# Sums of query squares in a grouped attention stage: float32 products of one column in place of two bfloat16 parts

## The diff under test

ScalarE now writes the high part of the query first and its square second, into a float32 tile that holds all four heads of the step. The conversion of the square to bfloat16 on ScalarE and the subtraction on VectorE are gone. TensorE takes the float32 squares as weights and one float32 column of ones as the moving operand: 16 products in a step in place of 32. VectorE's low part of the query now waits for the square too, and ScalarE waits, at the first head of a step, until the products of the step before have read the tile.

```diff
-        q_sq = sb("q_sq", [P, 2, 2 * ST, S], F32)
-        q_sq16 = [sb(f"q_sq{part}", [P, 2 * ST, H0, S], BF16) for part in range(2)]
-        ones16 = sb("ones16", [P, 1], BF16)
+        q_sq = sb("q_sq", [P, 2 * ST, H0, S], F32)
...
-            nc.gpsimd.memset(ones16[:], 1.0).then_inc(const_set, 1)
...
-                            for p in range(2):
-                                rows = q_sq16[p][:, 2 * t + par, 2 * pair:2 * pair + 2, :]
-                                last = nc.tensor.matmul(q_ss[:, at:at + 1], rows, ones16[:], start=(p == 0),
-                                                        stop=(p == 1))
+                            rows = q_sq[:, 2 * t + par, 2 * pair:2 * pair + 2, :]
+                            last = nc.tensor.matmul(q_ss[:, at:at + 1], rows, env.ones[:, 0:1], start=True, stop=True)
...
-            pe.wait_ge(const_set, 2)
...
-                if h >= 2:
-                    act.wait_ge(sq_ready, H0 * (n * per + k) + h - 1)
-                nc.scalar.activation(q_sq[:, h % 2], src, ACT.Square)
                 nc.scalar.activation(q[0][:, :, h, :], src, ACT.Copy).then_inc(act_out, 1)
-                act.wait_ge(act_out, 6 * (n * per + k) + 2 + h + 1)
-                nc.scalar.activation(q_sq16[0][:, :, h, :], q_sq[:, h % 2], ACT.Copy).then_inc(sq_high, 1)
+                if h == 0 and not (isinstance(n, int) and n == k == 0):
+                    act.wait_ge(ssq_ready, n * per + k)
+                nc.scalar.activation(q_sq[:, :, h, :], src, ACT.Square).then_inc(sq_ready, 1)
...
                 dve.wait_ge(act_out, 6 * (n * per + k) + 2 + h + 1)
+                dve.wait_ge(sq_ready, H0 * (n * per + k) + h + 1)
                 nc.vector.tensor_tensor(q[1][:, :, h, :], bank(k, QI + h)[:].rearrange("p (b s) -> p b s", s=S),
                                         q[0][:, :, h, :], ALU.subtract)\
                     .then_inc(free, 1)
-                dve.wait_ge(sq_high, H0 * (n * per + k) + h + 1)
-                nc.vector.tensor_tensor(q_sq16[1][:, :, h, :], q_sq[:, h % 2], q_sq16[0][:, :, h, :],
-                                        ALU.subtract).then_inc(sq_ready, 1)
```

More of the change, by code:

```diff
@@ L306, in attention0_phase @@
         kt_full, kt_high, kt_ready = map(sem, ("kt_full", "kt_high", "kt_ready"))
-        sq_high, sq_ready, ssq_ready, seq_ready, rq_ready = map(sem, ("sq_high", "sq", "ssq", "seq", "rq"))
+        sq_ready, ssq_ready, seq_ready, rq_ready = map(sem, ("sq", "ssq", "seq", "rq"))
         scores_ready, chain, shifted, exp_done, rden_ready, probs_ready = map(
```

## What the kernel has to compute

```python
def _rmsnorm(x, w):
    xf = x.astype(jnp.float32)
    var = jnp.mean(xf * xf, axis=-1, keepdims=True)
    return (xf * jax.lax.rsqrt(var + EPS)).astype(x.dtype) * w
q = (hidden_states @ Wq.T).reshape(bsz, q_len, H, HD).transpose(0, 2, 1, 3)
...
q = _rmsnorm(q, q_norm_w)
...
scores = jnp.einsum('bhqd,bhkd->bhqk', q, k) * scale
```

## Where the time went without the edit

| what | value |
|---|---|
| median time | 2949.58 us |
| profiled execution, its own time and its span | 2958.84 us, 2956.9 us |
| whole span: busy TensorE, VectorE, ScalarE, GpSimd | 81%, 68%, 43%, 38% |
| 100 to 1130 us (1030 us of the attention stage): busy TensorE, VectorE, ScalarE, GpSimd | 968.5, 709.2, 420.6, 326.5 us |
| granted TensorE clock in it | 1.00 |
| ScalarE conversion of the squares to bfloat16 (L570), one | 630 ns |
| VectorE subtraction that makes their low part (L665), one: least, median, most | 673, 692, 1347 ns |
| one-column bfloat16 products (L465) in the whole run, one | 1024, 163 ns |

### Its profile

How to read it: one execution, slowest core, us unless ns; L and a number is a source line. 1 busy time by engine, 2 the same in 40 slices (tenths; PEclk the granted TensorE clock), 3 DMA queues, 4 the chain that set the end, 5 groups by cost and what they waited for, 6 DMA issues and landing times. The chain is left out here.

```text
span 2956.9 us, 43369 instructions
## 1 busy us (share of the span) xinstructions
PE 2409.6 (81%) x16318; PEld 1307.0 (44%) x16488; DVE 2019.1 (68%) x3100; ACT 1270.9 (43%) x2438; POOL 1124.8 (38%) x880
## 2 busy tenths in 40 slices
PE   2999999999999996967686896322698888699999
PEld 2555555555555554634344453111344444334444
DVE  6666677666677665554545776994788887597675
ACT  3433344433444342122212442442567676356665
POOL 1323243323333211010103442376365555366666
PEclk9999999999999997579797998666899999799999
DMA  4000000000000000010001000001000000030000
GB/s 174 12 37 1 37 1 36 37 2 37 1 36 1 30 1 4 0 64 15 16 1 52 4 4 15 8 0 43 22 22 15 22 15 8 23 97 26 15 15 15
DMA packets 25349, 71.60 MB, mean 24 GB/s; under 512 B 3074, under 2 KB 11906, under 8 KB 22842
## 3 DMA queue, kind: packets, MB, share of 16 engines
q1 hardware_dynamic: 25146, 68.87, 6.7%
HBM read 63.62 MB, written 4.19 MB: 23 GB/s over the span
## 5 line engine op out<-in xcount | busy, mean ns | idle before, releaser
L517 PE MATMUL a_ring<-a_w,a_ot 128*128 128x512 bf16 x1504 | 336.6, 380 | 2.7 <-issue 0.3
L443 PE MATMUL a_ring<-x_high,a_w 128*128 128x512 bf16 x961 | 296.1, 379 | 0.0
L554 ACT ACTIVATE a_k_f<-a_ring 128x256 f32<-128x256 f32 x64 | 24.6, 384 | 490.5 <-PE a_ring L427 490.5
L2629 PE MATMUL f_ring<-f_xt,f_wgu 128*128 128x512 bf16 x877 | 229.8, 381 | 3.1 <-ACT f_part L2702 0.7
L704 DVE SCALAR_TENSOR_TENSOR x_res<-a_ring,tanh_gates,x_res 128x512 f32<-128x512 f32 x128 | 96.1, 751 | 199.4 <-PE a_ring L517 198.6
L2792 DVE SCALAR_TENSOR_TENSOR f_part<-f_ring,f_s_cols,f_part 128x512 f32<-128x512 f32 x224 | 167.9, 749 | 89.8 <-ACT f_part L2702 86.3
L517 PEld LDWEIGHTS a_ring<-a_w,a_ot 128*128 128x128 bf16 x1536 | 148.3, 98 | 168.7 <-issue 3.1
L2566 POOL TENSOR_TENSOR f_part<-f_part 128x512 f32<-128x512 f32 x112 | 159.4, 1423 | 118.2 <-DVE f_part L2792 118.2
L2702 ACT ACTIVATE f_part<-f_ring,f_s_cols 128x512 f32<-128x512 f32 x224 | 153.4, 686 | 118.2 <-PE f_ring L2629 118.2
L443 PE MATMUL a_ring<-x_low,a_w 128*128 128x512 bf16 x512 | 194.0, 379 | 6.6 <-issue 4.9
L385 POOL TENSOR_TENSOR a_q_r<-a_q_se,a_minus_half 128x16 f32<-128x16 f32 x32 | 92.8, 2901 | 276.9 <-DVE a_q_se L698 276.9
(11 more groups left out here) (329 smaller groups left out, 5859.6 us busy)
## 6 DMA issues: line engine op xcount, KB each, us to landing
staged<-in_w SPq DMA_DIRECT2D x8, 2560.0 KB, 9.4
staged<-in_f_w SPq DMA_DIRECT2D x14, 768.0 KB, 4.3
x_res<-in_x SPq DMA_DIRECT2D x4, 1024.0 KB, 8.8
ctx_f<-in_ctxT SPq DMA_DIRECT2D x4, 1024.0 KB, 15.7
a_c_rows<-in_ctx SPq DMA_DIRECT2D x4, 1024.0 KB, 5.4
a_rows_f<-in_ctx SPq DMA_DIRECT2D x16, 256.0 KB, 3.0
a_ct<-in_ctxT SPq DMA_DIRECT2D x16, 256.0 KB, 2.8
out_x<-x_res SPq DMA_DIRECT2D x16, 256.0 KB, 2.0
```

The costliest lines, as they stand in the source:

```text
L443: last = nc.tensor.matmul(out[:], wg[a][:, cols:cols + HD0], env.xt[b][:, c, (k % NS) * W:(k % NS + 1) * W], start=(c == 0 and i == 0), st ...
L517: last = nc.tensor.matmul(out[:], ot[a][:, h, t * P:(t + 1) * P], wg[b][:, WO0 + h * D:WO0 + (h + 1) * D], start=(h == 0 and i == 0), stop ...
L2629: last = nc.tensor.matmul(bank(key)[:], wgu[:, c, i, k * P:(k + 1) * P], xt[p][:, n % 2, k, :], start=(p == 0), stop=(p == 1))
```

## Expected

The prediction took TensorE to set the pace: 28 to 32 us added there, 31 to 34 us given back from waits, 2949.6 + 30 - 33 = about 2947 us, between 2934 and 2962; within 0.3% 0.52.

## Measured

The kernel now needs 3.1% more time.

The changed kernel took 3043.12 us (median of four runs, 3028.2 to 3055.3), the kernel before 2950.64 us in the same comparison. The ratio is 1.031, with a 95% interval of 1.026 to 1.036: slower by 3.1%.

What follows compares the result with a forecast made beforehand.

Steps and rivals of the forecast that it cites:

- TensorE sets the pace, VectorE and ScalarE have room: Where the change acts, TensorE is busy 968.5 of 1030 us, while VectorE and ScalarE have room.
- The price of a float32 product: Squares block on TensorE: 0.114 us each, sixteen about 1.89 us; 0.88 us more per step, 28 to 32 us in all.
- The block before: Squares on TensorE before the change: 32 bfloat16 one-column products take 1.01 us from their start to the next group's.
- The clock: TensorE's granted clock where the change acts: read as 1.00 before; the forecast has no term for a fall.
- What comes back from the waits: TensorE's waits in the attention stage: removing the two extra operations gives back 31 to 34 us.
- two waits of the mixing: TensorE waiting in mixing the values, twice per step: both vanish, 1.0 us per step, 31 us.
- the keys: TensorE's wait for the transposed keys ahead of the squares: gives back 0 to 3 us more.
- The worst case: Strongest way to the slower side: 23.0 us of waits return, float32 products cost 35 us more, 2962 us; slower 0.21.
- The first doubt: In the slower case: only the 23.0 us of recorded mixing waits come back.
- the second: In the slower case: float32 products on TensorE cost 1.1 us more each step, 35 us.

## Afterwards

### Why the prediction was wrong

**The main cause.** The kernel became slower by 92 us (3.1%) because the sums of squares stand on TensorE, which sets the pace, and in float32 they cost far more than in two bfloat16 parts. A block of 16 float32 products takes 3.56 us in each of 32 steps, one of 32 bfloat16 products 0.79 us: 89 us more. Behind the long block the granted clock falls, to a mean of 0.96 in a stage of 1133 us: about 45 us more. Against this the freed engines give back 36 us. The three come to about 98 us, and in the profiled executions the attention stage was 98 us longer; over the whole kernel, whose later stages vary, it was 92 us.

Two changes of the kernel show the parts. With bfloat16 products in the new order (on the high part of the squares alone, the same count of instructions) the kernel took 2903.3 us, 43 us less than the kernel before, 36 of them in the stage. With the float32 products in four groups between wide products in place of one block it took 2996.4 us with a granted clock of 1.00 in the stage, 47 us less than the 3043.1 us of the changed kernel. The differences of these times (93, 47 and 43 us) add up to 97 us whatever the cause; it is the rows of the stage that test the sum.

**TensorE sets the pace, VectorE and ScalarE have room: right.** Their busy time fell from 709 to 560 us and from 421 to 317 us in a window of 1030 us (which also holds 28 steps in place of 31), so these engines gained idle time, and only the waits of TensorE on them counted.

**The price of a float32 product: wrong, and this step failed first.** The prediction took a row of a later stage for eight products of two columns, 0.114 us each, and priced 16 products by it. The source of that row makes four products; the profile counts instructions, and a float32 product is two. The changed kernel shows it: 1024 instructions on the line of these products, as before, though half as many products are asked for. The spacing itself was right: 32 instructions in 3.56 us are 0.111 us each. The block before was misread too, at 1.01 us: the trace has lost the record of the first product behind it, and it took 0.79 us. Together they made 2.77 us a step into 0.88 us, and 89 us into 28 to 32 us. Beside the float32 block, bfloat16 instructions with one column follow each other every 0.025 us, and their weight load lasts 96 ns against 192 ns. The Trainium skill, "TensorE: Matmul & The Clock Gate", section "Weight-path perf modes — Fast Weight Load (FWL) and DoubleRow", states that the fast weight load is on when the number of weights is 128 and the type is not FP32. The traces agree in direction: the load is twice as long in float32, and in a float32 block weight loads run for 3.54 of 3.60 us. That the load mode is the reason for the spacing was not isolated by a run.

**The clock: left out, and worth half as much as the products.** The prediction took the granted clock of 1.00 in the stage before as given for the stage after. In the changed kernel it was 0.96 on average. Behind a block it fell to 0.50 for some microseconds, and the same 36 projection products took 9.62 us in place of 7.93 us. A block of bfloat16 one-column products drawn out to the same 3.6 us brought the clock to 0.96 and the time to 3041.8 us; the float32 ones in groups of 0.8 to 0.9 us, between wide products, kept it at 1.00. So what lowers it is the long stretch of one-column products, not float32. The Trainium skill, "TensorE: Matmul & The Clock Gate", "Part 1: The HAM clock gate", describes a gate between 1.2 and 2.4 GHz that follows how busy the array has recently been. The traces agree on the two levels, 0.50 and 1.00 of the full clock; in this case the clock was lost behind 3.6 us for which the profile lists the engine as busy throughout.

**What comes back from the waits: right in kind, a little small in size.** The prediction gave 31 to 34 us: two waits of the mixing at 0.5 us each in a step, read from the distance between starts, and up to 3 us for the keys. With the two operations gone and bfloat16 products kept, the stage was 36.0 us shorter, 1.16 us a step. The recorded idle time of the mixing alone, 23.0 us, would have been too low. The worst case that the prediction named, 2962 us, let only these 23.0 us come back and put the float32 products at 1.1 us more a step. The first doubt was not needed; the second was in the right place and much too small, as the step gained 2.77 us and the clock on top.

### What to carry to other kernels

The price of so narrow a product goes by the instruction: in float32 0.111 us with one moving column and 0.114 us with two, in bfloat16 0.025 us with one. Halving the number of products by going to float32 gains nothing where a float32 product is two such instructions. Count instructions in the row, and products in the source, before a price is taken from a row; the same count shows a missing record (35 where the source makes 36). Splitting into two bfloat16 parts is worth its work on other engines when TensorE is the bottleneck and they have room. Removing that work gave 36 us only in a kernel that kept bfloat16 products and left the low part of the squares out of the sum; a kernel that keeps the sum as exact and gains as much was not run. Keep narrow products in short groups between wide ones: here the same instructions cost 47 us less when spread in four groups, about 45 us of the stage because the clock stayed full.

### What the runs showed of the hardware that was not expected

The clock does not fall in every step: behind the block at 486.13 us it stayed at 1.00, and behind those at 449.49 and 521.09 us the 9 us showed 0.81, though the three blocks last the same 3.70 us. Of 30 such stretches of 9 us, one behind each block from 122.8 to 1191.4 us, 12 showed 1.00 and 17 showed 0.91 or less. One fall cost 1.69 us (9.62 less 7.93) in the 36 products that follow. What decides whether a block is followed by a fall is not shown.

TensorE's recorded idle time understates a wait. In one step of the kernel before, 0.46 us was recorded ahead of the first mixing, while the distance of the starts there shrank by 0.52 us (0.84 to 0.32). Over the window 23.0 us were recorded for both mixings and 3.6 us for the keys, 26.6 us; with the two operations gone the stage was 36.0 us shorter. The reading, not tested by a run, is that a product's recorded duration (0.38 us, at 0.22 us between starts) reaches into the wait behind it.
